# P·V with values as weights in four column tiles, a plain fp32 output projection, resident x, direct on-chip stacking and unrolled batches in a gated attention + MoE kernel

### What is the reference?

```python
def xattn(q_in, kv_in, mask, Wq, Wk, Wv, Wo):
    q, k, v = (einsum('bsi,ihd->bshd', ...) for each of Wq, Wk, Wv)
    q_g = q.reshape(b, s, KVH, G, HD).sum(axis=3)
    scores = where(mask, q_g @ k^T, -inf)            # b, 4 heads, 512, 512
    attn = softmax(scores / HD ** 0.5)
    out = attn @ v                                   # b, 4 heads, 512, 32
    return out.reshape(b, s, 128) @ Wo               # Wo is 128 x 512
x = x + tanh(g_xattn[0]) * xattn(layernorm(x), ctx_1024, mask_SxS2_bk0, Wq, Wk, Wv, Wo)
x = x + tanh(g_ffn[0]) * moe(layernorm(x), gate_w, gate_b, w1, b1, w2, b2)
# moe: softmax gate, top 2 of 8 experts, capacity 1280 rows each, relu(x w1 + b1) w2 + b2, weighted and added back
```

### What was edited?

P·V is done for a pair of query tiles at once. The values of a head (128x32) are the weight, and the transposed probabilities of two query tiles (128x256, plain fp32) move; the four heads write four strips of 32 partitions, so the output comes out already transposed. For that, the reciprocal row sums are spread over 32 columns, transposed on TensorE and multiplied in. The output projection is one plain fp32 product where there were three fp32r ones. All copies of the transposed probabilities are ScalarE's. x stays in a ring of four batches. q and k parts are copied from SBUF to SBUF, 16 transfers each. All batches are written out, with constant waits and no hardware loop. Some slots of the schedule move with it. `expert_phase` is as it was.

```diff
-        x_sb = sb("x_sb", [P, NT, D])
+        XB = 4
+        x_sb = sb("x_sb", [P, XB, NT, D])
...
-        pT_sb = sb("pT_sb", [P, 2, S])
+        TR = 3
+        pT_sb = sb("pT_sb", [P, TR, KVH, S])
...
+        PAIR_END = [PU * (j + 1) for j in range(NP)]
+        S_INV = [v + 1 for v in PAIR_END]
+        S_PV = [v + 2 for v in PAIR_END]
+        S_NORM = [v + 3 for v in PAIR_END]
+        S_Y = [PAIR_END[q // PAIR] + 4 + 2 * (q % PAIR) for q in range(NT)]
...
-            emit(0, 0, True, False, True)
-            with eng.Fori(0, (BATCHES - 4) // 2) as i:
-                emit(i * 2 + 1, 1, True, True, True)
-                emit(i * 2 + 2, 0, True, True, True)
...
+            for b in ITERATIONS:
...
-                for part in range(2):
-                    sp.dma_start(to[part], of[part][:].bitcast(F32)).then_inc(out, 16)
...
-                for g, part in enumerate(parts):
-                    sp.dma_start(to[g * HD:(g + 1) * HD].bitcast(F32),
-                                 of[part].rearrange("(h p) s -> p h s", p=HD)).then_inc(stacked, 16)
+                for g, part in enumerate(parts):
+                    for h in range(KVH):
+                        sp.dma_start(to[g * HD:(g + 1) * HD, h].bitcast(F32),
+                                     flat[part][h * HD:(h + 1) * HD].bitcast(F32)).then_inc(stacked, 16)
...
-                        nc.scalar.activation(pT_sb[:, 0], pT_ps[:, 0], ACT.Copy).then_inc(pT_even, 1)
+                        nc.scalar.activation(pT_sb[:, m % TR, u % KVH], pT_ps[:, u % 2], ACT.Copy).then_inc(pT_set, 1)
...
-                        nc.vector.tensor_copy(pT_sb[:, 1], pT_ps[:, 1]).then_inc(pT_odd, 1)
...
+                        nc.vector.tensor_tensor(oT_sb[:, g % 2], oT_ps, invT_sb[:], ALU.mult).then_inc(oT_set, 1)
...
-                        turn(oT_ps, o_sb[:]).then_inc(oT_made, 1)
...
+                            last = turn(invT_ps[:, c * P:(c + 1) * P], inv_rep[:, i].rearrange("p h e -> p (h e)"))
...
                         for t in range(NT):
-                            last = nc.tensor.matmul(o_ps[:, h * HD:(h + 1) * HD], pT_sb[:, u % 2, t * P:(t + 1) * P],
-                                                    v_sb[pp][:, t, h * HD:(h + 1) * HD],
-                                                    start=(t == 0), stop=(t == NT - 1))
+                            for h in range(KVH):
+                                heads = slice(h * HD, (h + 1) * HD)
+                                last = nc.tensor.matmul(oT_ps[heads], v_sb[bb % 2][:, t, heads],
+                                                        pT_sb[:, tiles, h, t * P:(t + 1) * P],
+                                                        start=(t == 0), stop=(t == NT - 1))
                         last.then_inc(weighed, 1)
...
-                        product(nc, y_ps[:], oT_hi[:], oT_lo[:], wo_hi[:], wo_lo[:], True, True).then_inc(y_made, 1)
+                        nc.tensor.matmul(y_ps[:], oT_sb[:, g % 2, c * P:(c + 1) * P], wo[:], start=True, stop=True)\
+                            .then_inc(y_made, 1)
```

More of the change, by code:

```diff
@@ L34 @@
 PARTS = P // HD
+PAIR = 2
+PU = PAIR * KVH
+NP = NT // PAIR
 UNITS = NT * KVH
@@ L65, in product, with at @@
     return nc.tensor.matmul(out, w_hi, x_hi, start=False, stop=stop)
+def at(s, b, slots):
+    return [(i, bb) for bb in (b, b - 1, b - 2) if 0 <= bb < BATCHES
+            for i, v in enumerate(slots) if v == s + UNITS * (b - bb)]
 def attention_phase(nc, a):
@@ L131, in attention_phase @@
         xn2T = sb("xn2T", [P, ND, P])
+        wk_raw, wv_raw, wq_sum = (probs[:, i].rearrange("p (c e) -> p c e", c=ND) for i in range(3))
+        wq_raw = mask_bias
         logits = sb("logits", [P, NT, E])
@@ L170, in attention_phase @@
         padded = sem("padded")
-        x_in = sem("x_in")
+        x_in = [sem(f"x_in{i}") for i in range(XB)]
         ctx_in = sem("ctx_in")
-        k_out = sem("k_out")
-        q_out = sem("q_out")
         k_stacked = sem("k_stacked")
         q_stacked = sem("q_stacked")
-        again_in = [sem(f"again_in{i}") for i in range(2)]
         x2_out = [sem(f"x2_out{i}") for i in range(2)]
@@ L191, in attention_phase @@
         turned = sem("turned")
-        pT_even = sem("pT_even")
-        pT_odd = sem("pT_odd")
+        pT_set = sem("pT_set")
         weighed = sem("weighed")
[L195 to L199, removed]
+        inv_step = sem("inv_step")
+        invT_made = sem("invT_made")
+        invT_set = sem("invT_set")
+        oT_set = sem("oT_set")
         y_made = sem("y_made")
@@ L223, in attention_phase @@
         LOADS = 6
-        S_X = 5
         NCONST = 13
         PREPARE_AT = {2: "k", J_K: "q", J_X + 1: "v", NA: "rest"}
+        STACKS = PARTS * KVH
         GD, GP = 11, 5
[L232 to L260, removed]
@@ L263, in attention_phase @@
-        k_parked, q_parked = (nc.dram_tensor(n, [2, P, S], F32, kind="Internal").ap() for n in ("k_parts", "q_parts"))
+        S_X = 5
+        PAIR_END = [PU * (j + 1) for j in range(NP)]
[3 more added lines that the diff above has]
+        S_Y = [PAIR_END[q // PAIR] + 4 + 2 * (q % PAIR) for q in range(NT)]
+        S_X2 = [v + 1 for v in S_Y]
+        S_LN = [v + 2 for v in S_Y]
+        S_T2 = [v + 5 for v in S_Y]
@@ new lines, in attention_phase, with ring_uses @@
+        S_L = [v + 7 for v in S_Y]
+        S_TOP = S_L[-1]
+        S_POOL, S_RATIO, S_SHARE, S_RANK = (S_TOP + i for i in (1, 2, 3, 4))
+        ITERATIONS = range(-1, BATCHES + 2)
+        def ring_uses(b, s):
+            n = b + 1
+            return ([("A", n, s)] if n < BATCHES and s < NA else []) \
+                + [("X", bb, q) for q, bb in at(s, b, S_T2)] + [("R", bb, 0) for _, bb in at(s, b, [S_RANK])]
+        RING = [use for b in ITERATIONS for s in range(UNITS) for use in ring_uses(b, s)]
@@ new lines, in ring_bank, with ring_free, columns @@
+        def ring_bank(use):
+            return a_ps[:, RING.index(use) % 2]
+        def ring_free(eng, use):
+            r = RING.index(use) - 2
+            if r >= 0:
+                what, n, k = RING[r]
+                if what == "A":
+                    eng.wait_ge(a_lo, n * NA + k + 1)
+                elif what == "X":
+                    eng.wait_ge(xn2T_set, n * NT + k + 1)
+                else:
+                    eng.wait_ge(gate_step, n * GD + 7)
+        def columns(m):
+            g = m // PAIR
+            swapped = g * PAIR % TR == TR - 1
+            i = m % PAIR
+            return 1 - i if swapped else i
@@ L284, in due @@
[L284 to L299, removed]
@@ L340, in emit @@
[L340 to L348, removed]
+                    if s == 2 and n + 1 < BATCHES:
+                        since(sp, x2_set, (n + 2 - XB) * NT)
+                        sp.dma_start(x_sb[:, (n + 1) % XB], x_v[n + 1]).then_inc(x_in[(n + 1) % XB], 16)
@@ new lines, in _ @@
+                    if s == 5 and n + 1 < BATCHES:
+                        sp.wait_ge(a_made, n * NA + 4)
+                        sp.dma_start(ctx_sb[:], c_v[n + 1]).then_inc(ctx_in, 16)
+                    if s == J_K + 1 and n < BATCHES:
+                        stack(n, k_stack[n % 2], k_flat, (0, 1, 0, 1), J_K, k_stacked)
+                    if s == J_Q + 1 and n < BATCHES:
+                        stack(n, q_stack[n % 2], q_flat, (0, 0, 1, 1), J_Q, q_stacked)
+                    for q, bb in at(s, b, S_LN):
+                        sp.wait_ge(x2_set, bb * NT + q + 1)
@@ L417, in normalise @@
                 for t in range(NT):
-                    nc.gpsimd.tensor_scalar(xn[:, t], x_sb[:, t], rstd[:, t:t + 1], shift[:, t:t + 1],
+                    nc.gpsimd.tensor_scalar(xn[:, t], x_sb[:, r % XB, t], rstd[:, t:t + 1], shift[:, t:t + 1],
                                             ALU.mult, ALU.add).then_inc(xn_set, 1)
-            def emit(b, par, main, prev, nxt):
-                n = b + 1
+            for b in ITERATIONS:
                 for s in range(UNITS):
-                    if isinstance(b, int) and b < 0 and s == 1:
+                    if b < 0 and s == 1:
@@ L425, in emit @@
                         normalise(0)
-                    for r, _ in normalises(b, s - NT):
-                        normalise(r)
-                    if it := due(s, b, par, main, prev, NT, 11, 4):
-                        q, bb, _ = it
+                    if s == S_X + NT and b + 2 < BATCHES:
+                        normalise(b + 2)
+                    for q, bb in at(s, b, S_LN):
                         m = bb * NT + q
-                        since(pool, aggr2_set, m + 1, passed)
-                        since(pool, xn2_set, m, passed)
+                        pool.wait_ge(aggr2_set, m + 1)
+                        since(pool, xn2_set, m)
@@ L484, in _ @@
         def _(act):
-            def emit(b, par, main, prev, nxt):
+            for b in ITERATIONS:
                 n = b + 1
                 for s in range(UNITS):
-                    if it := due(s, b, par, main, prev, UNITS, 1):
```

(109 more changed lines are left out.)

278 lines of the change are left out of this document (100 added, 178 removed).

### Where does the old version spend its time?

How to read it: one execution, slowest core, us unless ns; L and a number is a source line. 1 busy time by engine, 2 the same in 40 slices (tenths; PEclk the granted TensorE clock), 3 DMA queues, 4 the chain that set the end, 5 groups by cost and what they waited for, 6 DMA issues and landing times.

```text
span 2700.8 us, 44779 instructions
## 1 busy us (share of the span) xinstructions
PE 2597.4 (96%) x14593; PEld 2315.3 (86%) x14593; DVE 1074.0 (40%) x2478; ACT 1056.1 (39%) x2035; POOL 592.1 (22%) x964
## 2 busy tenths in 40 slices
PE   5999999999993999999999999999999999999998
PEld 4999998999993889889889988988988898898897
DVE  4776776777762423312411421331241232123111
ACT  2554455455541433423423432342342343234222
POOL 2253444454534111111001111101100110110000
PEclk7998999999996999999999999999999999999999
DMA  9666565566542422411411421240142132123011
GB/s 215 211 175 168 167 179 156 170 175 176 168 122 64 137 47 75 102 23 33 123 39 32 110 65 27 70 107 17 30 127 44 32 102 72 28 67 94 6 16 20
DMA packets 208740, 255.77 MB, mean 95 GB/s; under 512 B 39664, under 2 KB 107024, under 8 KB 208528
## 3 DMA queue, kind: packets, MB, share of 16 engines
q1 hardware_dynamic: 186336, 211.06, 27.4%
q0 software_dynamic: 22192, 42.15, 8.7%
HBM read 176.41 MB, written 76.76 MB: 94 GB/s over the span
## 4 chain that ended last, share of the span: by engine, by line
PE 67%; DMA 0%; DVE 0%; ACT 0%; POOL 0%; SPq 0%; issue 0%; POOLq 0%; DVEq 0%; ACTq 0%
PE h_ps L63 11%; PE h_ps L65 11%; PE h_ps L64 11%; PE y_ps L65 11%; PE y_ps L64 11%; PE y_ps L63 11%; PE t_ps L1154 1%; DMA b_rows<-in_b 0%; POOL out_rows L1036 0%; POOLq L846 0%; ACT y_sb L1064 0%; DVE xT_lo L1097 0%; DVE w_lo L1103 0%; SPq L966 0%; SPq L968 0%
## 5 line engine op out<-in xcount | busy, mean ns | idle before, releaser
L1128 DVE TENSOR_TENSOR h_lo<-h,h_hi 128x384 fp32r<-128x384 f32 (+1 forms) x384 | 232.2, 605 | 1283.6 <-ACT h_hi L1081 1283.6
L1080 ACT ACTIVATE h<-h_ps,b1T 128x384 f32<-128x384 f32 (+1 forms) x384 | 237.0, 617 | 1169.6 <-PE h_ps L65 1169.6
L63 PE MATMUL h_ps<-xT_hi,w_lo 128*128 128x384 f32 (+1 forms) x1536 | 546.2, 356 | 2.6 <-DVE xT_lo L1097 1.5
L65 PE MATMUL h_ps<-xT_hi,w_hi 128*128 128x384 f32 (+1 forms) x1536 | 546.3, 356 | 0.0
L64 PE MATMUL h_ps<-xT_lo,w_hi 128*128 128x384 f32 (+1 forms) x1536 | 544.6, 355 | 0.0
L63 PE MATMUL y_ps<-w_hi,h_lo 128*128 128x512 f32 x1280 | 505.7, 395 | 0.0
L65 PE MATMUL y_ps<-w_hi,h_hi 128*128 128x512 f32 x1280 | 503.6, 393 | 0.0
L64 PE MATMUL y_ps<-w_lo,h_hi 128*128 128x512 f32 x1280 | 502.5, 393 | 0.0
L1036 POOL DMA_INDIRECT out_rows<-y_sb,give x80 | 132.8, 1660 | 882.3 <-ACT y_sb L1064 865.2
L63 PEld LDWEIGHTS h_ps<-xT_hi,w_lo 128*128 128x128 f32 x1536 | 289.4, 188 | 36.1 <-issue 5.1
L64 PEld LDWEIGHTS h_ps<-xT_lo,w_hi 128*128 128x128 f32 x1536 | 289.0, 188 | 30.8
(11 more groups left out here) (142 smaller groups left out, 3040.7 us busy)
## 6 DMA issues: line engine op xcount, KB each, us to landing
staged<-in_w SPq DMA_DIRECT2D x256, 256.0 KB, 2.8
ctx_sb<-in_ctx SPq DMA_DIRECT2D x16, 1024.0 KB, 7.1
x_sb<-in_x SPq DMA_DIRECT2D x16, 1024.0 KB
k_stack<-k_parts SPq DMA_DIRECT2D x64, 256.0 KB, 5.0
q_stack<-q_parts SPq DMA_DIRECT2D x64, 256.0 KB, 4.6
x_again<-in_x SPq DMA_DIRECT2D x64, 256.0 KB, 4.0
out_rows<-x SPq DMA_DIRECT2D x64, 256.0 KB, 2.5
xn_table<-xn SPq DMA_DIRECT2D x64, 256.0 KB, 2.2
```

The costliest lines, as they stand in the source:

```text
L63: nc.tensor.matmul(out, w_lo, x_hi, start=start, stop=False)
L65: return nc.tensor.matmul(out, w_hi, x_hi, start=False, stop=stop)
L1080: nc.scalar.activation(h[:, g % 2, 0:n], h_ps[:, g % 2, 0:n], ACT.Relu, bias=bias)
L1128: nc.vector.tensor_tensor(h_lo[:, g % 2, 0:n], h[:, g % 2, 0:n], h_hi[:, g % 2, 0:n].bitcast(F32), ALU.subtract).then_inc(h_lo_set, 1)
```

### What were the times without the change?

| | before |
|---|---|
| median of three runs | 2707.6 us |
| span of the profiled execution | 2700.8 us |
| PE (TensorE) busy, whole span | 2597.4 us, 96% |
| DVE / ACT / POOL busy | 1074.0 / 1056.1 / 592.1 us |
| attention, from the first score to the last unit's | about 55 us to 822 us |
| expert phase | about 870 us to the end |
| DMA moved | 255.77 MB |

### What happened to the run time?

The edit cost 3.0% of the run time.

The changed kernel is slower: 2802.3 us (median of 4 runs, 2800.58 to 2806.83) against 2713.9 us for the kernel before beside it, a ratio of 1.0299 (95% interval 1.026 to 1.0337). The ratios given here are estimates with an interval of their own and not quotients of two medians, which would be 1.0326 here.

What follows compares the result with a forecast made beforehand. It took TensorE to bound the attention phase and summed -90 + 10 - 12 - 3 + 24 = -71 us, giving 2637 us, range 2590 to 2700.

Steps and rivals of the forecast that it cites:

- What P·V saves: Attention's P·V: two products in flight, 3.7 us a pair of query tiles instead of 6.5, 90 us less over 32 pairs.
- The output projection: Attention's output projection as one plain fp32 product: from 0.77 us to an estimated 0.93, 10 us more over 64 tiles.
- What is given back: Attention slots where ScalarE's exp and copies outlast TensorE's work: 1.5 us a batch, 24 us more.
- The forecast's first step: Attention phase: TensorE is the limit, busy 46.97 of 47.00 us a batch, so only its own time counts.
- The loop's edge: Attention's batch loop: writing the batches out removes seven edges, 12 us less.
- The start: First stacking, ahead of the first score: it loses its way through DRAM, 3 us less.
- The other side named in the forecast: P·V's column tiles don't overlap: 7.4 us a pair, 29 us more, about 2735 us; slower had 0.12.

### Why was the prediction wrong?

The forecast was 2637 us, from 71 us less; measured were 88 us more, and the time lies outside the range. The main cause is that TensorE, in its fixed program order, came to stand at waits that the new schedule puts in its way: its idle time from first to last score rose from 14.0 to 146.3 us, and the granted clock fell from 0.97 to 0.90. With the logits product and the gate behind it placed one slot earlier, and nothing else, the kernel took 2741.4 us in place of 2802.3; with the reciprocals made earlier as well, 2712.4 us, and the clock was 0.98. A second cause, worth 29.5 us in the trace, is that the experts' loop lies at another place of TensorE's program: with 32 idle instructions added, the expert phase went from 1856.9 to 1827.9 us. A third, about 10 us, is at the start, where VectorE stood 9.89 us for a load.

**What P·V saves: right in kind, and undersized.** The forecast took two column tiles in flight, 3.7 us a pair of query tiles in place of 6.5, 90 us in all. A pair took 1.86 us at its fastest, the 1.9 us that the forecast had worked out for four in flight and set aside, and the 32 pairs took 65 us; against some 207 us before that is about 142 us less. The argument that only two would overlap because the two records of one plain fp32 product share a strip was false. The Trainium skill, page "TensorEngine Tiling (Array Packing)", section "Theoretical Speedup", gives up to four times for a dimension of 32; by the output projection here (about 0.8 us for one plain fp32 product of 512 columns, so 16 of 256 in a row would be some 6.4 us) the trace shows about 3.4, an estimate, and agrees.

**The output projection: nearly right.** 0.93 us was forecast for the plain fp32 product, in place of 0.77. After the change a projection and the score behind it take 1.10 us from start to start (420.88 to 421.98), of which a score is about 0.3; so about 0.8 us and hardly a loss, where 10 us were forecast.

**What is given back: this step failed.** The forecast gave 24 us for light slots in which ScalarE's exp and copies last longer than TensorE's work, and no other wait. The idle time grew by 132 us, and ScalarE's load does not explain it: with half of the copies back on VectorE the kernel took 2797.9 us, and with all of them on ScalarE, but logits and reciprocals early, 2712.4 us. The 24 us were counted from sums of work in a slot. What cost the time was the order in a slot, and each of these could have been read from the diff. The logits product shares a bank with the output projection, and now stood in the slot of the residual addition that frees it: 34.9 us. `ratio` on ScalarE waits for GpSimd, whose gate step now falls behind a layernorm, and holds up the next exp: 36.1 us before the transposes of probabilities. The transposes of reciprocals stand at a slot's head and need VectorE's last work of the slot before: 29.8 us. The rank product waits for VectorE's low part: 18.3 us. The forecast's first step, that only TensorE's own time counts because TensorE is the limit, held only as long as TensorE was late everywhere; with P·V gone from 14 of 16 slots it catches up with the others.

The clock is a term that the forecast did not have. The changed kernel and the variant with logits and reciprocals early have the same 4542 records between the scores; at a clock of 0.90 they kept TensorE busy for 670.8 us, at 0.98 for 632.3 us. That variant still has 104.6 us of idle time there, and its stretch from first to last score, 736.9 us, is 24 us shorter than the kernel before's: so P·V pays in the attention phase once the worst waits and the low clock are gone, and the start and the expert phase take the gain away. An estimate of the stretch from first to last score (148 us less for P·V at full clock, 132 us more idle time, some 48 us for the clock, as 670.8 x (1 - 0.90/0.97)) gives 32 us more where 56.0 were measured; no run says where the other 24 us of busy time come from.

**And behind these waits stands VectorE.** With logits and reciprocals both earlier the kernel took 2712.4 us, and TensorE still waited 46.7 us for reciprocals; ahead of one of these waits VectorE was busy for 5.68 of 5.71 us. With TensorE's transposes moved out of the way, that wait fell to 2.5 us and 56.1 us came up at two others for VectorE (2733.9 us). With the statistics for a later batch out of these slots as well, the stretch from first to last score fell by 11 us. So a batch has slots in which TensorE was the limit only by P·V, and the average of 36 busy us in 47 for VectorE did not show them.

**The loop's edge: right in kind, its size open.** Twelve us were forecast for writing the batches out. The kernel before with that alone lost 12.0 us of idle time between the scores (14.0 to 2.0 us), but that stretch of its profiled execution is only 3 us shorter, at a clock of 0.96 in place of 0.97. By the runs it is 1.2% faster (ratio 0.9883, 0.9822 to 0.9944), some 32 us and at least 15, which is more than was forecast.

**The start: 3 us less forecast, 11.0 us more measured.** The forecast had the way through DRAM going away and nothing coming in its place. The direct way itself is as long as the old one: from the end of q's low part to the first score 11.6 us in both kernels, since 16 transfers of 64 KB take SyncE 9.96 us to issue, where four of 256 KB took 1.74. The loss has another source, which the forecast did not name: in the first pass the statistics of batch 1 moved from slot 9 to slot 5, ahead of work that the first score needs, and VectorE stood 9.89 us for the load of x. With the statistics put later, the first score started at 53.9 us in place of 64.0; the kernel before had it at 54.7.

**The other side named in the forecast** was that the column tiles would not overlap, with 2735 us. (By the forecast's own terms, 29 + 10 - 12 - 3 + 24, it would have been about 2756 us.) They do overlap, and the kernel is slower for another reason: as a way to lose, the forecast named more work for TensorE, and not waits.

### What carries over to other kernels?

When the limiting engine gets less to do in a schedule woven by slots, its gain is what the other engines leave it in each slot: cut the trace at each slot and compare busy times there, not in the average. For each small step that moves, ask what it shares (a bank, a buffer, an engine's order) and which slot frees it; moving one step by a single slot was worth some 65 us here. And look at phases that the change does not touch: their part of the span shows losses that no sum of the changed code contains.

### What did the hardware show that was not expected?

- Four column tiles with plain fp32 products of 256 moving columns, taken head by head: 16 products (32 records) in 1.86 us at their fastest, 0.058 us for each record from start to start.
- The place of a hardware loop in TensorE's program costs time: 3.4 to 4.1 us of idle time at each of five edges, and a granted clock of 0.50 over the first 4.2 us behind each, 29.5 us in all; with 32 met waits added ahead of it the idle time was 1.8 us in total. Two positions 32 instructions apart were compared; which positions are bad, and why, was not tried. The same 32 waits lengthened attention by 13.5 us in one kernel and not in another (736.9 to 734.6 us).
- The granted clock is not told by the idle share alone. Between the scores it was 0.97 at 2% idle, 0.90 at 18%, and 0.98 at 14% with logits and reciprocals early; and in the kernel before with written-out batches it was 0.90 over 260 to 360 us, with TensorE busy throughout. What lowers it in that stretch was not found. The Trainium skill, page "TensorE: Matmul & The Clock Gate", section "What's actually happening", names 1.2 and 2.4 GHz as its two levels; the traces agree with the lower one where the granted clock is 0.50, behind an edge of the experts' loop, with fp32r products of 512 columns 0.43 us apart there and 0.23 us apart elsewhere.
- Issuing a DMA of 32 rows of 2 KB, SBUF to SBUF, took SyncE 0.62 us (8 in 4.94 us); one of 256 KB from DRAM took 0.44 us (4 in 1.74 us).
